# Mixture-of-experts stage: gate and up weights requested ahead of the preceding expert's down weights, and the scatter's index copy and waits moved

**Profiler page.** The page is one execution under the profiler, slowest core; times in us unless marked ns, Lnnn a source line. Parts: engine busy times, 40 slices in busy tenths (PEclk is TensorE's granted clock), DMA queues, the critical chain, the costliest instruction groups (busy, mean ns, idle before and its releaser), DMA issues. The chain is left out here.

```text
span 1576.8 us, 28683 instructions
## 1 busy us (share of the span) xinstructions
PE 1381.6 (88%) x8664; PEld 825.2 (52%) x8664; DVE 1031.9 (65%) x3318; ACT 755.9 (48%) x1679; POOL 214.9 (14%) x252
## 2 busy tenths in 40 slices
PE   1489999999999699999979999997689899999994
PEld 0145555555555444444455555654333577778773
DVE  7888899998987645456456777777578544345210
ACT  4466777777767632332247666666310033233231
POOL 2100000000000000000021000000100155555453
PEclk7599999999999999999989999998799999999997
DMA  8423333233330300000010000000600488888884
GB/s 277 82 88 92 88 99 96 82 108 88 99 94 26 121 1 0 0 0 0 1 41 15 14 14 13 13 2 1 229 20 34 131 240 233 244 241 243 234 242 96
DMA packets 75989, 147.43 MB, mean 93 GB/s; under 512 B 13444, under 2 KB 42980, under 8 KB 71696
## 3 DMA queue, kind: packets, MB, share of 16 engines
q1 hardware_dynamic: 63552, 116.78, 22.8%
q0 software_dynamic: 12368, 29.77, 8.9%
HBM read 112.16 MB, written 34.34 MB: 93 GB/s over the span
## 5 line engine op out<-in xcount | busy, mean ns | idle before, releaser
L341 ACT ACTIVATE probs_t<-ps_sc 128x512 f32<-128x512 f32 x256 | 152.4, 596 | 148.9 <-PE ps_sc L449 147.3
L683 DVE CUSTOM_DVE_ANT_0 masked_scores<-ps_max,band_mask 128x192 bf16<-128x192 f32 (+1 forms) x512 | 177.5, 384 | 38.3 <-PE ps_max L432 34.7
L1082 PE MATMUL f_ps<-f_xt,w_t 128*128 (+1 forms) x704 | 158.5, 379 | 4.9 <-DVE f_xt L1027 2.4
L2512 DVE TENSOR_TENSOR d_inter<-d_silu_g,d_su 128x384 f32<-128x384 f32 x32 | 17.7, 554 | 179.4 <-PE d_su L2233 174.6
L432 PE MATMUL ps_max<-k_stack,q_stack 96*128 96x192 bf16 (+1 forms) x512 | 95.9, 271 | 41.0 <-DMA k_stack<-dr_parts 21.3
L1665 ACT ACTIVATE c_probs<-c_s,c_negmax 128x128 f32<-128x128 f32 x256 | 90.7, 366 | 58.1 <-DVE c_negmax L1750 57.4
L336 ACT ACTIVATE nf_above<-nf_scaled,nf_sign_at 128x512 f16<-128x512 bf16 x165 | 115.7, 713 | 3.8 <-DVE nf_scaled L786 3.8
L446 PE MATMUL ps_sc<-band_mask,identb 128*128 128x512 bf16 x256 | 99.1, 387 | 20.3 <-DMA q_stack<-dr_max 20.3
L1082 PEld LDWEIGHTS f_ps<-f_xt,w_t 128*128 128x128 bf16 x704 | 68.8, 98 | 87.4 <-issue 4.4
L432 PEld LDWEIGHTS ps_max<-k_stack,q_stack 96*128 96x128 bf16 x512 | 46.2, 100 | 110.9 <-DVE row_max L683 53.7
L2102 POOL DMA_INDIRECT out<-d_h,d_scatter_now x64 | 97.2, 1518 | 48.7 <-POOL d_scatter_now L2096 20.7
(11 more groups left out here) (329 smaller groups left out, 2747.7 us busy)
## 6 DMA issues: line engine op xcount, KB each, us to landing
d_wgu<-in_ex_gu SPq DMA_DIRECT2D x32, 1024.0 KB, 7.2
d_wdown<-in_ex_d SPq DMA_DIRECT2D x32, 512.0 KB, 4.2
dr_parts<-qk_parts SPq DMA_DIRECT2D x16, 768.0 KB, 3.4
q_stack<-dr_parts SPq DMA_DIRECT2D x192, 64.0 KB, 2.8
k_stack<-dr_parts SPq DMA_DIRECT2D x192, 64.0 KB, 2.9
out<-x_sb SPq DMA_DIRECT2D x17, 256.0 KB, 2.4
nf_w<-in_nf_w POOLq DMA_DIRECT2D x3, 1408.0 KB, 15.3
x_sb<-in_x SPq DMA_DIRECT2D x4, 1024.0 KB, 7.2
```

Source lines behind the costliest of these rows:

```text
L341: act.activation(pt[:, c, :], SP[c % 2][:].rearrange("p a w -> p (a w)"), ACT.Exp, scale=D0 ** -0.5).then_inc(s_e, 1)
L683: op = dve.tensor_tensor_reduce(masked[:, c % 2, k, off:off + hi - lo], M[c % 2][:, k, off:off + hi - lo], mask[:, k, off:off + hi - lo], ...
L1082: mm = pe.matmul(bank[:], w12[:, m, kt, ft * P:(ft + 1) * P], xt[:, q, kt, bass.ds(g * N, N)], start=(kt == 0 and q == 0), stop=(kt == KT ...
```

**Timings so far.**

| | before |
|---|---|
| three timed runs | 1582.96, 1582.13, 1573.13 us (median 1582.13) |
| the profiled execution | 1578.65 us, span 1576.8 us |
| TensorE busy with matmuls, over the span | 1381.6 us (88%) |
| TensorE busy, 1350 to 1450 us (experts) | 99.72 of 100 us |
| TensorE busy, 1550 to 1577 us (the end) | 5.20 of 27 us |
| DMA share, 1350 to 1450 us | 0.86, 243 GB/s |
| gate and up transfer, from issue to landing | 1024 KB, median 7.2 us |
| down transfer | 512 KB, median 4.2 us |
| scatter on GpSimd, 64 indirect DMAs | 97.2 us, mean 1518 ns of one |

**Computes.**

```
x = x + attention0(norm(x), ctx);  x = x + ffn0(norm(x))
x = x + attention1(norm(x), ctx);  x = x + moe(norm(x))

def moe(x):                       # E = 32 experts, K = 6, H = 512, I = 256, CAP = 192
    scores = sqrt(softplus(h @ gate_w.T));  topk_idx = top_k(scores + bias, K)
    topk_w = ROUTE_SCALE * normalised scores of the chosen experts
    xb[e, pos] = h[token]                        # rows of each expert, up to CAP
    g = xb @ w_gate[e].T;  u = xb @ w_up[e].T
    yb = (silu(g) * u) @ w_down[e].T
    routed[token] += topk_w * yb[e, pos]
    shared = clip(silu(h @ sg.T) * (h @ su.T), -10, 10) @ sd.T
    return routed + shared
```

**Modification.** SyncE's loop over the experts now asks for the gate and up weights of expert e+2 as soon as `up(e)` is done, and for the down weights of expert e+1 behind them, when `down(e-1)` is done. Before, both requests of one expert stood together, so that the gate and up request of the next expert stood behind a wait for `down`. In the scatter, the copy of the index column on GpSimd and the wait for that copy now come ahead of the wait for the preceding expert's scatter; and each of the two indirect DMAs waits for its own half of `yo`, where both waited for both halves.

```diff
             def scatter(e, par, start):
-                if not start:
-                    pool.wait_ge(s_sc, 32 * e)
                 pool.tensor_copy(sst[:, par, :], sidx[:, bass.ds(e, 1), :].rearrange("p o a -> p (o a)")).then_inc(s_sci, 1)
                 pool.wait_ge(s_sci, e + 1)
-                pool.wait_ge(s_yo, 2 * e + 2)
-                pool.wait_ge(s_o, 16 * (NB + 2))
-                pool.nop(nofuse=True)
+                if start:
+                    pool.wait_ge(s_o, 16 * (NB + 2))
+                else:
+                    pool.wait_ge(s_sc, 32 * e)
                 for a in range(2):
+                    pool.wait_ge(s_yo, 2 * e + a + 1)
+                    pool.nop(nofuse=True)
                     pool.indirect_dma_start(out, bass.IndirectOffsetOnAxis(ap=sst[rows_of[a], par, a:a + 1], axis=0),
                                             yo[a][:, par, :], None, compute_op=ALU.add).then_inc(s_sc, 16)
...
             def body(q, first, build, last):
 
-                for k in range(2 if last else 4):
+                for k in range(4):
                     e = 4 * q + k
-                    sp.wait_ge(s_um, e + 1)
-                    load_gu(sp, e + 2, k % 2)
-                    sp.wait_ge(s_dn, 2 * e + 2)
-                    load_down(sp, e + 2, k % 2)
+                    if not (last and k >= 2):
+                        sp.wait_ge(s_um, e + 1)
+                        load_gu(sp, e + 2, k % 2)
+                    if not (first and k == 0) and not (last and k == 3):
+                        sp.wait_ge(s_dn, 2 * e)
+                        load_down(sp, e + 1, (k + 1) % 2)
```

**Outcome.** The kernel needs nearly the same time, 0.32% less.

| | before | after |
|---|---|---|
| median of 20 runs | 1576.04 us | 1571.71 us |
| lowest to highest | 1568.11 to 1583.25 us | 1568.26 to 1576.26 us |
| span of the profiled execution | 1576.8 us | 1571.3 us |

The medians differ by 4.3 us, a ratio of 0.9973; the ratio after to before, as estimated from all these runs, is 0.9968, with a 95% interval of 0.9955 to 0.9982. The lowest runs are equal; it is the long ones that are gone. The prediction took its base, 1582.13 us, from three runs; 20 runs of the same kernel give 1576.04 us.

A forecast was written before the change was run, and what follows sets the result against it. The prediction took TensorE to set the pace in the expert stage and the chain of scatters to hold the end: 1582.1 - 5.0 (weight waits) - 6.0 (end) = 1571 us, range 1561 to 1579.

The forecast's parts named there:

- The waits for weights: Expert 10's gate and up weights: an earlier request removes 3.4 us idle plus 1.6 us slow matmuls, 5.0 us.
- The down weights queued behind: Expert stage: down weights, now requested behind gate and up weights, have an expert's time of slack and cost nothing.
- The end of the span: Up to the last expert's first scatter, held only by the chain of scatters: shorter links and less lateness save 6 us.
- The link: Landing of one scatter to the next's start: moving the copy ahead saves about 0.9 us each, 2.7 us over three.
- the lateness of the scatters: Expert 30's scatter began 5.6 us after its first half was weighed; shorter links would drain much of that away.
- The mechanism that was set against the forecast: Moved gate and up transfers lengthen landings; TensorE waits about 0.5 us at 32 experts, some 1598 us; slower: chance 0.05.
- The sum: Whole kernel: 1582.1 us less 5.0 us for weight waits and 6.0 us at the end gives 1571 us.

**Why the prediction was right on the time and wrong on half of the gain.**

The main cause of the 4.3 us (1576.04 to 1571.71 us, ratio 0.9968): TensorE no longer waits for gate and up weights that were requested too late. With the new request order alone the ratio to before was 0.9981 (0.9965 to 0.9997) and, on another chip, 0.9980 (0.9958 to 1.0002), which is some 3 us; the rest comes from the index copy ahead of the wait, which paid only together with the new order. In the profile of the kernel before TensorE waited 3.37 us for those of expert 10 and then ran 16 matmuls in 4.51 us instead of 2.87 us; in that of the kernel after it waits for no weights at all. With the scatter's edits alone the time did not move (ratio 1.0006, 0.9984 to 1.0028) and TensorE still waited 3.5 us for such weights.

**The waits for weights: right, and near the right size.** The prediction took 5.0 us for the wait of one expert and the slow matmuls behind it. Up to expert 23 the stage became 3.5 us shorter in the two profiles, or 5.2 us without the 1.68 us that expert 1's gate matmuls took longer in every later profile; with the scatter's edits alone it was 3.1 us longer than with all edits, which is its two waits there, of 1.44 and 1.63 us. The slow matmuls came with the long wait alone: the granted clock was 0.62 over the 4.51 us of matmuls behind the 3.37 us of idle time, and 1.00 over those behind the two shorter waits, which took 2.84 us. What the prediction had too narrow is the reason: it laid the late request on one late moment of SyncE. That moment came again in the other profile with the old order (for expert 10 the request went out 6.80 and 6.72 us after the buffer was free), but it is not needed: with the scatter's edits alone one transfer that was requested at the usual time took 9.9 us from its request to the matmul that waited for it. The old order leaves each transfer only about one expert's time, mostly 8.1 to 10.1 us; the new one leaves 12.1 to 13.6 us. The spread agrees with waits that come and go: before, 20 runs lay between 1568.11 and 1583.25 us, after, between 1568.26 and 1576.26 us.

**The down weights queued behind: right.** The prediction held that asking for them later costs nothing, and TensorE waits for none.

**The end of the span: wrong, 0.6 us instead of 6.** This is the step that failed, and it has two parts. The end is the time from TensorE's last matmul to the last expert's first scatter. The prediction took 6 us off it: about 0.9 us from every link of the chain of scatters, and the rest as lateness of the chain that would drain away. It fell from 9.26 to 8.65 us.

The link, the time from the landing of one expert's scatter to the start of the next, was mis-sized. Before, 0.18 us of copy and 0.80 us of idle time lay between a landing and the next scatter, and the prediction counted about 0.9 us of it as saved when the copy goes ahead. Most of the 0.80 us is not the copy's: without the copy 0.66 us still lie between the landing and the indirect DMA. ScalarE waits for the same landing, and from its start to the scatter's it is 0.95 us before (1556.63 to 1557.58 us) and 0.66 us after (1551.65 to 1552.31 us). The saving is 0.29 us a link, a third of what was counted. ScalarE's line of before:

```profile
1556.63 0.69 ACT L2337 ACTIVATE d_h<-d_sy,d_slot_w 128x512 f32<-128x512 f32 x1 [3.36 <-DMA out<-d_h,d_scatter_now]
```

And the lateness of the scatters did not drain away. Past expert 24 a scatter still begins 5.15 to 7.58 us after its first half is weighed, since it waits for the landing of the one ahead; after the change GpSimd stands 84.1 us at that wait. The landing is long because the weights move at the same time: with no weights loaded after the first two experts, the scatters of experts 27 to 30 follow their rows by 0.85 to 1.03 us (that of expert 31, whose rows come 2.9 us after those of expert 30, stands 4.76 us behind them), and the end takes 4.47 us instead of 8.65 us. The Trainium skill, page "DMA: Bandwidth & Descriptors", section "SWDGE vs HWDGE vs iDMA", has each DMA engine go round-robin between the queues that GpSimd's DMAs and SyncE's DMAs feed; the gaps between scatters in the middle of the stage, 3.5 us at the least without weights and 5.3 us with them, agree with that. For the same reason the waits per half of the rows did nothing (1569.81 us without them, 1569.98 us with them): the rows had been there for some 5 us.

**The mechanism that was set against the forecast was partly real.** The prediction named, as the way to a slower kernel, that gate and up transfers moved into the time of the scatters would lengthen their landings. In the middle of the stage they do: between one expert's second scatter and the next one's first, the middle experts show 6.07 us in the full change and 5.13 us with the scatter's edits and the old request order. TensorE did not come to wait for rows, as that way supposed. At the end of the span a price of the new order is not shown: with the copy behind the landing the end took 10.73 and 11.20 us under the new order and 9.26 us under the old, but with the copy ahead it took 8.65 to 8.92 us under the new and 9.27 us under the old, and each old figure is from one profile.

What is shown is what the copy ahead gives under the new order. The end was 10.73 and 11.20 us without it and 8.65, 8.92 and 8.84 us with it, and on one chip the full change lay 3.3 us below the request order alone (1569.98 against 1573.28 us). Some 2 us of it are the end: the first scatter of expert 24 begins 5.6 us after its rows in every profile, and from there to the last expert seven links of 0.29 us follow. About 2 us more, in the profiled executions, lie past the end of the looped quads, where TensorE's stretch over two experts took 27.1 and 27.3 us with the order alone and 24.4 to 25.5 us with the copy ahead as well; why the scatters' timing acts there stays open. Under the old order the same edits moved neither the end (9.27 against 9.26 us) nor the time (ratio 1.0006); why stays open as well.

**The sum.** The forecast of 1571 us lies close to the measured 1571.71 us by luck, because two errors cancel: the gain was 4.3 us where 11 were forecast, and the base was 1576.04 us over 20 runs where the prediction used 1582.13 us from three.

**What to carry to other kernels.**

A gap in the timeline between a copy and the DMA that uses it need not be what moving the copy saves: look for another engine that waits for the same landing, and measure from there. A transfer whose request stands behind an unrelated wait in a queue has its slack cut to what is left after that wait; compare that slack with the transfer's time under load, not with its median, and expect the loss to come and go between executions. A request moved earlier moves traffic too: find the serial chain that runs beside it, and see what it costs there before counting the gain.

**What the runs showed of the hardware that was not expected.**

TensorE stopped in the midst of the gate matmuls of expert 24, the first past the looped quads, in every profile, for 3.5 to 5.2 us with weight transfers and 2.45 us without, and waited for nothing that the profile shows. Three timelines: after, the order alone (again), and no weight loads.

```profile
1471.87 1.41 PE L2230 MATMUL d_su<-d_h,d_wgu 128*128 128x192 f32 x7
1476.80 2.62 PE L2230 MATMUL d_su<-d_h,d_wgu 128*128 128x192 f32 x9 [3.53 <-issue]
```

```profile
1475.53 3.25 PE L2229 MATMUL d_su<-d_h,d_wgu 128*128 128x192 f32 x9 [5.18 <-issue]
1478.58 4.18 PE L2235 MATMUL d_su<-d_h,d_wgu 128*128 128x192 f32 x16
```

```profile
1475.81 1.57 PE L2218 MATMUL d_su<-d_h,d_wgu 128*128 128x192 f32 x8 [2.45 <-issue]
```

In the 6 us around it in the kernel after (1471 to 1477 us), the DMA queues' view (packets, MB, share) has one transfer of instructions:

```profile
q8 instruction: 1, 0.02, 1.0%
```

Each of the eight profiles has one such transfer within the stop, and none in the 140 us ahead of it. The Trainium skill, page "Runtime: NRT & Kernel Launch", section "Instruction fetch mechanics", says that a taken branch to a page of code that is not held forces a DMA fetch ahead of execution. The place, the one instruction transfer and the shorter stop with less DMA traffic agree with a wait for such a fetch; that the end of the loop is such a branch is not shown, and no run here isolates it. After the longest stop, the granted clock was 0.50 (1.2 GHz) over the nine gate matmuls that were left. They took 3.25 us and the 16 up matmuls 4.18 us, where without weight transfers eight gate matmuls took 1.57 us and the 16 up matmuls 2.76 us. By these rows the stop cost, as an estimate, about 2.9 us more than its own length. The clock did not fall in the profile without weight transfers (1.00 behind the stop of 2.45 us).
